# TensorE's order in a state-space scan: what stands between two transposed tiles that share a PSUM bank

**Trace summary.** How to read it: one execution, slowest core, us unless ns; L and a number is a source line. 1 busy time by engine, 2 the same in 40 slices (tenths; PEclk the granted TensorE clock), 3 DMA queues, 4 the chain that set the end, 5 groups by cost and what they waited for, 6 DMA issues and landing times.

```text
span 301.8 us, 5861 instructions
## 1 busy us (share of the span) xinstructions
PE 273.9 (91%) x1638; PEld 232.4 (77%) x1639; DVE 212.1 (70%) x602; ACT 169.4 (56%) x352; POOL 160.4 (53%) x204
## 2 busy tenths in 40 slices
PE   5768999889989999998999999979799999999991
PEld 1557887768656877678998989779689899999980
DVE  7699999967995867621576899956988755445541
ACT  1463879997769557579516763404234435544530
POOL 8327999999999522466460060604428342343333
PEclk9999999999999999999999999999989999999998
DMA  4293000000000003020445340222217523222110
GB/s 120 39 247 109 2 1 1 2 0 0 0 2 0 1 3 105 1 78 29 106 111 152 82 150 34 89 74 66 79 42 211 142 74 79 66 56 69 47 52 0
DMA packets 18299, 19.02 MB, mean 63 GB/s; under 512 B 5658, under 2 KB 15383, under 8 KB 18210
## 3 DMA queue, kind: packets, MB, share of 16 engines
q1 hardware_dynamic: 16338, 13.96, 18.2%
q0 software_dynamic: 1936, 4.76, 4.2%
HBM read 13.75 MB, written 6.04 MB: 66 GB/s over the span
## 4 chain that ended last, share of the span: by engine, by line
PE 38%; issue 10%; DVE 8%; POOL 4%; ACT 2%; DMA 2%; SPq 0%; ACTq 0%; DVEq 0%; POOLq 0%
PE ps L1607 32%; PE ps L1966 3%; POOL sorted_rows L704 2%; PE ps L1746 1%; DMA acc<-sorted_rows 1%; POOL r L696 1%; DVE hidT L1554 1%; DMA sorted_rows<-xB,posi 1%; PE ps L1855 1%; ACT xB L910 1%; DVE e1r L1454 1%; DVE begins L1429 1%; PE ps L1856 1%; DVE G L1380 1%; ACT BCz L899 0%
## 5 line engine op out<-in xcount | busy, mean ns | idle before, releaser
L1204 DVE SCALAR_TENSOR_TENSOR acc<-ps,convw,acc 128x511 f32<-128x511 f32 (+2 forms) x60 | 44.3, 747 | 4.2 <-ACT acc L851 2.6
L1607 PE MATMUL ps<-e1r,rT 128*128 (+1 forms) x190 | 38.1, 347 | 1.0 <-issue 0.5
L1607 PE MATMUL ps<-e,hidT 128*128 x228 | 37.3, 312 | 0.1
L1607 PEld LDWEIGHTS ps<-e1r,rT 128*128 128x128 f32 (+1 forms) x190 | 30.8, 192 | 5.9 <-issue 1.5
L1607 PEld LDWEIGHTS ps<-e,hidT 128*128 128x128 f32 x228 | 33.3, 191 | 1.0 <-issue 0.9
L1607 PE MATMUL ps<-m,xch 128*128 128x196 f32 x192 | 33.5, 331 | 0.7 <-ACT xch L1019 0.7
L1607 PEld LDWEIGHTS ps<-m,xch 128*128 128x128 f32 x192 | 31.6, 190 | 1.3 <-ACT xch L1019 1.1
L1023 ACT CAST rT<-ps 128x128 fp32r<-128x128 f32 x19 | 5.1, 266 | 46.7 <-PE ps L1856 46.7
L1607 PE MATMUL ps<-rT,m1r 128*128 128x512 f32 x120 | 29.9, 402 | 0.0
L779 POOL DMA_INDIRECT out_h<-acc,ids x19 | 18.9, 995 | 19.3 <-DVE acc L1568 18.8
L1607 PE MATMUL ps<-uT,winr 128*128 128x512 f32 x100 | 27.2, 403 | 0.7 <-DVE uT L1197 0.6
(11 more groups left out here) (266 smaller groups left out, 652.5 us busy)
## 6 DMA issues: line engine op xcount, KB each, us to landing
BCz<-in_L_ffn_W SPq DMA_DIRECT2D x4, 576.0 KB, 5.8
acc<-sorted_rows SPq DMA_DIRECT2D x19, 98.0 KB, 2.1
acc<-sorted_rows SPq DMA_DIRECT2D x19, 96.0 KB, 2.0
stg<-in_L_ffn_W SPq DMA_DIRECT2D x4, 384.0 KB, 3.5
stg<-in_L_ffn_W SPq DMA_DIRECT2D x8, 192.0 KB, 4.2
sorted_rows<-sorted_rows SPq DMA_DIRECT2D x4, 194.0 KB, 3.3
m<-in_L_attn_mlp_W SPq DMA_DIRECT2D x1, 576.0 KB, 5.7
stg<-in_L_attn_mlp_W SPq DMA_DIRECT2D x1, 384.0 KB, 4.7
```

Source lines behind the costliest of these rows:

```text
L1204: ins = V.scalar_tensor_tensor(acc[:, n % 4, d:S], ps[:, n % 3, 0:S - d], convw[:, n % NCT, k:k + 1], acc[:, n % 4, d:S], ALU.mult, ALU.add)
L1607: return T.matmul(o, l, r, start=start, stop=stop)
```

**Timings so far.**

| what | us |
|---|---|
| device time, median of 3 (lowest, highest) | 303.59 (303.35, 304.06) |
| profiled execution: its own time | 303.57 |
| its span | 301.8 |
| TensorE (PE) busy in the span | 273.9 (91%) |
| VectorE, ScalarE, GpSimd busy | 212.1, 169.4, 160.4 |
| TensorE busy, 86 to 100 us | 12.74 of 14.00 |
| TensorE busy, 100 to 111 us | 9.76 of 11.00 |
| TensorE busy, 111 to 122.5 us | 11.44 of 11.50 |
| PE before turn_gated (L1746) waits for ACT's xB copy (L866), 86 to 122.5 us | 1.4 in 2 waits (0.68 each, at 86.42 and 90.46) |
| PE before xtok (L1681) waits for ACT's copy of a gated tile (L899), same stretch | 0.7 in 2 waits |
| PE before a product (L1607) waits for DVE's MT (L1230), same stretch | 0.7 in 1 wait |

**Reference program.**

```python
zxbcdt = u @ in_proj_W                       # (4, 512, 192) -> z, xBC, dt
xBC = silu(causal_dwconv(xBC, conv_w, conv_b))
y = ssd_scan(xh, dt, A, Bm, Cm) + xh * D     # h = h*exp(dt*A) + dt*B*x ; y = h @ C
y = rmsnorm(y * silu(z), ssm_norm_w)
res = x + y @ out_proj_W
h2 = gelu(rmsnorm(res, norm2_w) @ mlp_W1) @ mlp_W2
...
out = h + moe(layernorm(h))                  # 4 experts, top 1
```

**Modification.** From unit 4 on, TensorE has a unit, a segment sum or an output product between any two transposed tiles of bank 5. `turn_gated(2)` moves behind `scan(4)`, `xtok(10)` behind `scan(5)`, `turn_gated(3)` behind `seg(2)`, `xtok(11)` behind `scan(6)`, `xtok(14)` behind `scan(10)`, and so on. On ScalarE `square(3)` and `square(4)` come ahead of `keep_turned(2)` and `keep_turned(3)`. No work is added or taken away.

```diff
@@ -946,10 +946,12 @@
                 k = n - SCAN0
-                if k >= 2:
+                if 2 <= k < 4:
                     keep_turned(k - 2)
                 if k >= 1:
                     square(k - 1)
+                if k >= 4:
+                    keep_turned(k - 2)
                 if n in XTOK_STEPS and n != 10:
                     xtok(XTOK_STEPS[n])
...
@@ -1793,14 +1795,18 @@
                 k = n - SCAN0
                 if k == -2:
                     bc(0)
-                if k >= 2:
+                if 2 <= k < 4:
                     turn_gated(k - 2)
                 if k >= 0:
                     scan(k)
+                if k == 4:
+                    turn_gated(k - 2)
                 if n in TURN_STEPS:
                     turn_u(TURN_STEPS[n])
-                if n in XTOK_STEPS:
+                if k < 4 and n in XTOK_STEPS:
                     xtok(XTOK_STEPS[n])
+                if k == 5:
+                    xtok(XTOK_STEPS[n - 1])
                 if n in Z_STEPS:
                     project_z(Z_STEPS[n])
@@ -1884,7 +1890,9 @@
             seg(2)
+            turn_gated(3)
             scan(6)
+            xtok(11)
             seg(3)
             scan(7)
             turn_gated(4)
@@ -1900,16 +1908,16 @@
             scan(9)
             out_proj(0, 3)
             turn_gated(6)
+            scan(10)
             xtok(14)
-            scan(10)
+            out_proj(1, 0)
             turn_gated(7)
-            out_proj(1, 0)
+            scan(11)
             xtok(15)
-            scan(11)
+            out_proj(1, 1)
             turn_gated(8)
-            out_proj(1, 1)
+            scan(12)
             turn_gated(9)
-            scan(12)
             out_proj(1, 2)
             turn_gated(10)
             out_proj(1, 3)
```

**Outcome.** New time over old: 1.0087, so slower.

| | before | changed |
|---|---|---|
| device time, median (us) | 303.47 | 305.91 (305.57 to 306.62) |
| ratio, 95% interval | | 1.0087 (1.0064 to 1.0111) |
| profiled execution: its own time, span (us) | 303.57, 301.8 | 306.62, 304.8 |
| TensorE busy in the span (us) | 273.9 | 279.0 |
| ScalarE, GpSimd busy (us) | 169.4, 160.4 | 169.6, 161.6 |

The account below looks back on a forecast made before the run. The prediction took ScalarE, not TensorE, to set the pace in mid-scan. Scan(8) 1.4 us later, less 0.4 given back, made +1.0, less perhaps 0.2 of slack: 304.4 us, range 303.2 to 305.7.

Parts of the forecast that it names:

- unit 8 is bound by the chain from ScalarE's decays over GpSimd's wB to VectorE's mask: Mid-scan: scan(8) waits 0.67 us for its mask, behind ScalarE's table load and decays, GpSimd's wB and VectorE's mask.
- waits removed from TensorE ahead of it are worth nothing: Ahead of scan(8): removing TensorE's two 0.68 us waits before turned tiles doesn't count, unless ScalarE reaches the decays earlier.
- the first of the two tiles reaches ScalarE 1.5 us later: At xtok(10), now behind scan(5): ScalarE's copy starts near 91.3 instead of 89.82, +1.5 us.
- the copy of the gated tile behind `square(4)` costs another 0.8: At xtok(11): it needs gated tile 3's copy, now behind square(4), so its transpose is waited for: +0.8 us.
- For the decays 2.3 in all: At ScalarE's decays: they come 2.3 us later after the delays at xtok(10) and xtok(11).
- 0.9 us is swallowed because GpSimd was busy until then: After the decays: GpSimd was busy until 98.69, the decays' first half done near 97.76, so 0.9 us is absorbed.
- At unit 8 it forecast 1.4: At scan(8): start 1.4 us later, once GpSimd's busy time has absorbed part of the decays' delay.
- the part of the change behind unit 8 gives back 0.4 us: Behind scan(8): scan(10) loses its 0.57 us wait but its state product still wants Bw; about 0.4 us back, an estimate.
- the other swaps near nothing: Behind scan(8): the swaps other than the one at scan(10) change the time by near nothing.
- The sum: +1.0: Whole kernel: +1.4 at scan(8) less 0.4 behind it, passed to the end by a nearly dense TensorE: +1.0 us.

**Why the change made the kernel slower, and where the prediction fell short.**

The main cause: the new order hands ScalarE two transposed tiles of the convolved input later, ScalarE works in order, and the decays that everything from unit 8 on waits for stand behind those tiles in its list. In the profile of the changed kernel the table load ahead of the decays began 98.69 us into the span against 95.44 before, 2.46 us later once the 0.79 us lost ahead of the scan are taken off, and unit 8 began 1.92 us later. With only the part of the change that acts ahead of unit 8 the same 1.91 us was measured there, and the kernel took 305.34 us (ratio 1.0050, interval 1.0033 to 1.0068). With the change in place and only 1.76 us of ScalarE's other work moved behind the decays, unit 8 began 1.24 us earlier and the kernel took 305.01 us instead of 305.91. With the change in place and only the transposes of these two tiles put back ahead of units 5 and 6, the table load began 97.56 us into the span (1.13 us earlier) and unit 8 0.79 us earlier; the total, 305.74 us, doesn't show it. About three quarters of the loss arise ahead of unit 8 in this way (1.92 of the 2.60 us by which TensorE came late to the transposes of the residual, the start of the MLP), the rest behind it. The Trainium skill, page "PSUM — Partial Sum Buffer", section "Engine vs sequencer instructions", says that the queues of ScalarE, VectorE and GpSimd are strict FIFO and that matmuls start and complete in program order; the trace agrees: ScalarE stood still for 1.89 us ahead of a copy while the work behind it, the recomputed first norm, ran only after it.

The prediction, step by step:

- That unit 8 is bound by the chain from ScalarE's decays over GpSimd's wB to VectorE's mask, and that waits removed from TensorE ahead of it are worth nothing: right. TensorE's two bank waits of 0.68 us disappeared and unit 8 was late all the same; it waited 0.49 us for the mask where it had waited 0.67. As a rule it has a limit: with the two tiles put back, VectorE was held until 100.84 us by unit 7, which TensorE reached late, though GpSimd's wB was there at 100.35.
- That the first of the two tiles reaches ScalarE 1.5 us later: 1.97 was measured. The prediction let unit 4 run straight through. But its addition to the state (the product Bw x xB) was brought forward to a point where GpSimd had not finished Bw (87.81 + 0.62 = 88.43; the product began at 88.48 after a wait of 0.47). TensorE ran on from there without a gap, and unit 5's last product began at 91.30, though the state it has to wait for was written at 90.61 (89.82 without the 0.79 of the start), where the prediction had it at 89.81.
- That the copy of the gated tile behind `square(4)` costs another 0.8: 0.5 was measured (2.46 - 1.97). The square takes ScalarE 0.5 us; of the 0.85 us that it was said to fill, 0.23 was a wait for TensorE that had been there before, as the row of the copy at 93.80 says. For the decays 2.3 in all was forecast and 2.46 measured, but that is close by luck: one term was 0.5 too small and the other 0.3 too large.
- That 0.9 us is swallowed because GpSimd was busy until then: 0.8 was (2.46 - 1.65). The prediction stopped there; VectorE's eight products with the decays then took 2.38 us from first to last instead of 2.20, as the factors of the second half came only at 102.71 (102.40 + 0.31), and with its next two operations 0.27 more was lost. At unit 8 it forecast 1.4 and 1.92 was measured.
- That the part of the change behind unit 8 gives back 0.4 us: this is the step that failed, in sign and not only in size. It counted on unit 10's product Bw x xB starting earlier by most of the wait of 0.57 us, and has no term for the four transposes moved behind that product (0.44 us), which are still to be done. Before, GpSimd had Bw at 110.35 (109.74 + 0.61) and the product began at 110.72, so it could come at most 0.37 earlier; it came 0.32 earlier after a wait for Bw of 0.75 us (113.11, less the 2.71 by which unit 8 began later on the profile's clock), less than the 0.44 still to be done. The removal of the 0.57 gained nothing. And it called the other swaps near nothing: with `xtok(14)` later, ScalarE's squares of the residual (`square_res`), the copy of gated tile 7 and its part of the MLP's weights (`m1_hi`) came later, VectorE's part (`m1_lo`) waited 1.03 us for the last (0.63 before), and the state of unit 11, behind it in VectorE's list, kept unit 12's last product waiting (0.49 us). With only the order from `turn_gated(6)` on changed, TensorE came to the residual's transposes 0.72 us late; with `m1_hi` moved up in the changed kernel the changed kernel's delay there fell by 0.73 us.
- The sum: +1.0 was forecast and +2.60 us measured at the residual's transposes. Of the 1.6 us between them 0.5 lies ahead of unit 8 and 1.1 behind it (+0.68 where -0.4 was forecast). Slower was forecast and came; 305.91 us lies above the range's 305.7.

What isn't settled is how much of the 0.7 us lost behind unit 8 reaches the end: with only that part of the change the kernel took 303.70 us beside 303.65 (ratio 0.9990 to 1.0024), and the two parts timed alone add up to 1.7 us where the whole change cost 2.6 (1.9 to 3.4). The part of the program behind varied between 165.0 and 166.5 us from profile to profile with the same instructions, and some executions lost 0.8 us ahead of the scan; together that is enough to cover it.

**What to carry to other kernels.**

When two kinds of tile share a buffer, the wait of the producer for that buffer is the visible cost, but the consumer's list is what may be on the path: before putting work between the two, follow what stands behind the second tile on the consuming engine, here a table load and the decays of the next pass. A wait taken away on an engine ahead of a point where it waits for something else is worth nothing as long as that something is still the last to be ready, and work brought forward soon meets its next operand (Bw twice) or a bank that is not yet read (once). In a sum, count the work that was moved behind the point of comparison, too.

**What the runs showed of the hardware.**

- The activation table load took 1.28 us (98.69), and the first exponential began 1.29 us after its start. The Trainium skill, page "ScalarE: Activation LUTs", section "What ACT_TABLE_LOAD costs", gives 1283 ns for the load, which the trace agrees with, and 1380 ns of drain beside it, which doesn't show here: the read of the accumulator ahead of the load was recorded until 98.67 (98.48 + 0.19) and the exponential began at 99.98, with the load's end; the measurement decides.
- The 0.8 us ahead of the scan: in the changed kernel's profiled execution 36 products of the look-up took 3.06 us at 14.60 and 2.93 at 20.46, where those of before took 1.70 at 14.12 and 1.69 at 19.58, with the same instructions. The first 36, at 10.67, had taken 3.04 and 2.98, and from 26.28 on both took 1.70. So by the durations TensorE went over to about twice the pace near 13.6 us before and near 23 us in the changed kernel, after work without a gap since 10.67 in the first and with none over 0.2 us in the second; in the changed kernel with the first norm moved behind the decays it did so near 18. The granted clock reads 1.00, the level of 2.4 GHz, in all these stretches, so it doesn't show this. The slower products fill the 2.32 us for which TensorE waited at 18.68 before; what comes behind them is late. What makes one execution start this way isn't shown. Of the other six profiles three were 0.8 us late at `scan(0)` as well: those of the kernel with only the order up to `turn_gated(6)` changed, of the changed kernel with the second `m1_hi` early, and of the changed kernel with the two tiles put back.
